# Inputs regrouped into fewer transfers, first x and last stores over two queues, in an attention and mixture-of-experts kernel

**Profile.** One profiled execution on the slowest core, in us unless ns is written; L12 is line 12 of the kernel. 1 busy time (PEld: TensorE's weight loads), 2 busy tenths in 40 slices (PEclk: granted clock), 3 DMA queues, 4 the chain that ended last, 5 costly groups with the idle time before them and its releaser, 6 DMA issues.

```text
span 83.7 us, 1310 instructions
## 1 busy us (share of the span) xinstructions
PE 78.8 (94%) x443; PEld 63.4 (76%) x443; DVE 59.0 (70%) x186; ACT 35.6 (43%) x76; POOL 21.1 (25%) x28
## 2 busy tenths in 40 slices
PE   5999799999999999999999999999999999999940
PEld 5988576686797858868887678869877588699930
DVE  0198798999699879983799869906994099178040
ACT  6005858913920486627202596327004851190000
POOL 2050609139910451060001730230003300600000
PEclk9999999999999999999999999999999999999999
DMA  0698997000000000030000000030000000300003
GB/s 20 178 222 319 330 396 321 4 4 0 8 0 0 0 0 0 0 125 12 0 0 0 0 0 0 0 125 0 0 4 8 0 0 0 125 0 0 0 8 117
DMA packets 1878, 4.87 MB, mean 58 GB/s; under 512 B 208, under 2 KB 720, under 8 KB 1744
## 3 DMA queue, kind: packets, MB, share of 16 engines
q1 hardware_dynamic: 1728, 4.52, 15.3%
q10 hardware_dynamic: 144, 0.28, 1.3%
HBM read 3.75 MB, written 1.05 MB: 57 GB/s over the span
## 4 chain that ended last, share of the span: by engine, by line
PE 83%; DMA 9%; ACT 2%; DVE 1%; DVEq 1%; issue 0%
PE ps_hid L663 8%; PE ps_hid L665 8%; PE ps_hid L664 8%; PE ps_y L718 7%; PE ps_y L720 7%; PE ps_y L719 7%; DMA w<-in_w 5%; PE ps_hid L693 4%; DMA x<-in_x 4%; PE ps_a L771 2%; PE ps_t L823 2%; PE ps_b L771 2%; PE ps_t L820 2%; PE ps_b L809 2%; PE ps_a L805 2%; PE ps_t L752 2%
## 5 line engine op out<-in xcount | busy, mean ns | idle before, releaser
L439 DVE SCALAR_TENSOR_TENSOR hid_lo<-ps_hid,unit_rest,hid_hi 128x512 fp32r<-128x512 f32 x32 | 22.5, 745 | 10.6 <-ACT hid_hi L352 10.6
L352 ACT ACTIVATE hid_hi<-ps_hid 128x512 fp32r<-128x512 f32 x32 | 16.5, 609 | 6.3 <-PE ps_hid L693 6.3
L663 PE MATMUL ps_hid<-xT_hi,w_hi 128*128 128x512 f32 x28 | 11.5, 411 | 0.2 <-DVE hid_lo L439 0.2
L665 PE MATMUL ps_hid<-xT_hi,w_lo 128*128 128x512 f32 x28 | 11.1, 396 | 0.0
L664 PE MATMUL ps_hid<-xT_lo,w_hi 128*128 128x512 f32 x28 | 11.1, 395 | 0.0
L718 PE MATMUL ps_y<-hid_hi,w_hi 128*128 128x512 f32 x24 | 10.2, 427 | 0.0
L720 PE MATMUL ps_y<-hid_lo,w_hi 128*128 128x512 f32 x24 | 9.5, 396 | 0.0
L719 PE MATMUL ps_y<-hid_hi,w_lo 128*128 128x512 f32 x24 | 9.5, 395 | 0.0
L304 POOL TENSOR_TENSOR sc_lo<-sc,sc_hi 128x512 fp32r<-128x512 f32 x4 | 5.2, 1292 | 13.4 <-ACT sc_hi L379 13.4
L374 ACT ACTIVATE route<-ps_t 128x512 fp32r<-128x512 f32 x3 | 1.8, 600 | 14.1 <-PE ps_t L783 14.1
L281 POOL TENSOR_TENSOR rstd<-var_eps,minus_half 128x4 f32<-128x4 f32 x3 | 3.0, 1009 | 15.2 <-DVE var_eps L454 15.2
(11 more groups left out here) (145 smaller groups left out, 166.2 us busy)
## 6 DMA issues: line engine op xcount, KB each, us to landing
w<-in_w SPq DMA_DIRECT2D x2, 512.0 KB, 4.8
x_byT<-in_xT SPq DMA_DIRECT2D x1, 1024.0 KB, 9.2
x<-in_x SPq DMA_DIRECT2D x1, 768.0 KB, 7.2
outT_d<-outT SPq DMA_DIRECT2D x3, 256.0 KB, 2.5
early<-in_early ACTq DMA_DIRECT2D x1, 273.5 KB, 2.8
x<-in_x SPq DMA_DIRECT2D x1, 256.0 KB, 3.1
outT_d<-outT SPq DMA_DIRECT2D x2, 128.0 KB, 2.1
late<-in_late SPq DMA_DIRECT2D x1, 184.5 KB, 4.5
```

Source lines behind the costliest of these rows:

```text
L352: act.activation(hid_hi[:, b, :], hid_bank(k), ACT.Relu).then_inc(hid_hi_ready, 1)
L439: dve.scalar_tensor_tensor(hid_lo[:, b, :], hid_bank(k), unit_rest[:, b, 0:1].bitcast(F32), hid_hi[:, b, :].bitcast(F32), ALU.max, ALU.sub ...
L663: pe.matmul(acc, w1_hi[:, w], cols(xT_hi, g), start=True, stop=False)
L665: pe.matmul(acc, w1_lo[:, w], cols(xT_hi, g), start=False, stop=False)
```

**Timings so far.**

| | us |
|---|---|
| time, median of 3 runs (lowest to highest) | 85.2 (85.0 to 85.3) |
| the profiled execution's own time | 85.54 |
| its span in the trace | 83.7 |
| TensorE busy in the span | 78.8 (94%) |
| VectorE, ScalarE, GpSimd busy | 59.0, 35.6, 21.1 |
| TensorE clock granted | 1.00 throughout (its 2.4 GHz level) |

**Computes.**

```python
xn = layernorm(x)                                   # over the 128 features
q, k, v = split(xn @ W_qkv.T + b_qkv)
M = where(i >= j, 0.99 ** (i - j), 0)               # per sequence of 256
att = (q @ k.T / sqrt(128) * M) @ v
routed = argmax(xn @ router_w.T + router_b)         # 1 of 32 experts
y_e = relu(relu(xn @ w1[e] + b1[e]) @ w2[e] + b2[e])   # hidden size 32
out = x + att + y_routed
```

**Patch.** The first 512 tokens of x are loaded as two transfers of 64 partitions, one issued by SyncE and one by ScalarE. `early` (273.5 KB) and `late` (184.5 KB) become one transfer `small`, issued by ScalarE behind its half of x and a first activation. w1's blocks 0 to 3 (QUAD = 4), 256 of its 512 KB, are a transfer of their own; blocks 4 to 7 and w2 are one (`weights`), the mask and the other x one (`later`). Each of the two last stores is split by partitions over the two queues. `rest_product` is done in two halves, the first ahead of hidden block 4 and the second in the place of the whole, and in group 0 ScalarE's `scores_hi` moves behind `evacuate_x`. What is computed is the same.

```diff
-        early = sb("early", [P, A_W])
-        late = sb("late", [P, L_W])
-        mask = sb("mask", [P, SEQ])
+        small = sb("small", [P, L_W])
+        w1_first = sb("w1_first", [P, QUAD * P])
+        weights = sb("weights", [P, (NB - QUAD) * P + NB * D])
+        later = sb("later", [P, SEQ + TOK - GT])
+        mask = later[:, 0:SEQ]
...
+        def x_tile(n, t):
+            if n == 0:
+                return x_first[:, t * P:(t + 1) * P]
+            return later[:, SEQ + (n - 1) * GT + t * P:SEQ + (n - 1) * GT + (t + 1) * P]
+        def w1_cols(w):
+            if w.stop <= QUAD * P:
+                return w1_first[:, w]
+            return weights[:, w.start - QUAD * P:w.stop - QUAD * P]
+        def w2_cols(w):
+            return weights[:, (NB - QUAD) * P + w.start:(NB - QUAD) * P + w.stop]
...
-            sp.dma_start(x[:, 0:GT], x_d[:, 0:GT]).then_inc(x0_in, 16)
+            sp.dma_start(x_first[0:P // 2], x_d[0:P // 2]).then_inc(x0_in, 16)
             sp.wait_ge(x0_in, 16)
-            sp.dma_start(w1[:], w1_d).then_inc(w1_in, 16)
-            sp.dma_start(late[:], late_d).then_inc(late_in, 16)
-            sp.dma_start(w2[:], w2_d).then_inc(w2_in, 16)
-            sp.dma_start(mask[:], mask_d).then_inc(mask_in, 16)
-            sp.dma_start(x[:, GT:], x_d[:, GT:]).then_inc(xrest_in, 16)
+            sp.wait_ge(x1_in, 16)
+            sp.dma_start(w1_first[:], w1_d).then_inc(w1_in, 16)
+            sp.dma_start(weights[:], weights_d).then_inc(weights_in, 16)
+            sp.dma_start(later[:], later_d).then_inc(later_in, 16)
             sp.dma_start(x_byT[:], xT_d).then_inc(xT_in, 16)
             for n in range(last):
                 sp.wait_ge(out_ready, n + 1)
                 sp.dma_start(cols(out_d, n), cols(outT, n)).then_inc(out_stored, 16)
             for h in range(2):
                 sp.wait_ge(half_ready, h + 1)
-                sp.dma_start(half(out_d, h), half(outT, h)).then_inc(out_stored, 16)
+                sp.dma_start(half(out_d, h)[0:P // 2], half(outT, h)[0:P // 2]).then_inc(out_stored, 16)
...
+            act.dma_start(x_first[P // 2:P], x_d[P // 2:P]).then_inc(x1_in, 16)
             act.wait_ge(ones_ready, 1)
             act.activation(warm[:], ones[:, 0:1], ACT.Relu).then_inc(warm_done, 1)
             act.wait_ge(warm_done, 1)
-            act.dma_start(early[:], early_d).then_inc(early_in, 16)
+            act.dma_start(small[:], small_d).then_inc(small_in, 16)
...
             act.wait_ge(w1_in, 16)
             w1_early, w1_rest = slice(0, W1_ENDS[0] * P), slice(W1_ENDS[0] * P, E * H)
-            act.activation(w1_hi[:, w1_early], w1[:, w1_early], ACT.Copy).then_inc(w1_hi_ready, 1)
+            act.activation(w1_hi[:, w1_early], w1_cols(w1_early), ACT.Copy).then_inc(w1_hi_ready, 1)
             act.wait_ge(xT_late_ready, 1)
             act.activation(xT_hi[:, first(1)], xk_first[1], ACT.Copy).then_inc(xT_hi_ready, 1)
             act.wait_ge(setup_mm, 2)
             act.activation(lean_b[:], set_up_late[:, 0:1], ACT.Copy).then_inc(rowb_ready, 1)
-            act.wait_ge(late_in, 16)
-            act.activation(b1_hi[:], late[:, L_B1:L_UNIT], ACT.Copy).then_inc(b1_ready, 1)
-            act.activation(unit_hi[:], late[:, L_UNIT:L_W], ACT.Copy).then_inc(b1_ready, 1)
-            act.activation(b2_parts[:], late[:, L_B2:L_B1], ACT.Copy).then_inc(b2_hi_ready, 1)
-            act.activation(w1_hi[:, w1_rest], w1[:, w1_rest], ACT.Copy).then_inc(w1_hi_ready, 1)
+            act.activation(b1_hi[:], small[:, L_B1:L_UNIT], ACT.Copy).then_inc(b1_ready, 1)
+            act.activation(unit_hi[:], small[:, L_UNIT:L_W], ACT.Copy).then_inc(b1_ready, 1)
+            act.activation(b2_parts[:], small[:, L_B2:L_B1], ACT.Copy).then_inc(b2_hi_ready, 1)
+            act.wait_ge(weights_in, 16)
+            act.activation(w1_hi[:, w1_rest], w1_cols(w1_rest), ACT.Copy).then_inc(w1_hi_ready, 1)
             act.wait_ge(u_ready, 1)
             evacuate_keys(0)
             evacuate_route(0)
-            act.wait_ge(w2_in, 16)
             w2_early, w2_late = slice(0, W2_ENDS[0] * D), slice(W2_ENDS[0] * D, NB * D)
-            act.activation(w2_hi[:, w2_early], w2[:, w2_early], ACT.Copy).then_inc(w2_hi_ready, 1)
+            act.activation(w2_hi[:, w2_early], w2_cols(w2_early), ACT.Copy).then_inc(w2_hi_ready, 1)
             for g in range(NG):
                 n = g + 1
                 for b in range(QUAD):
                     hidden_hi(g, b)
                 if g == 0:
-                    act.activation(w2_hi[:, w2_late], w2[:, w2_late], ACT.Copy).then_inc(w2_hi_ready, 1)
+                    act.activation(w2_hi[:, w2_late], w2_cols(w2_late), ACT.Copy).then_inc(w2_hi_ready, 1)
                     value_hi(0)
                     act.wait_ge(rest_mm, 1)
                     act.activation(rest_out[:], ps_t[:, 0:1], ACT.Copy).then_inc(rest_ready, 1)
                     act.activation(rest_back[:], ps_t[:, 0:1], ACT.Copy, scale=-1.0).then_inc(rest_ready, 1)
-                    scores_hi(0)
                 if g < last:
                     evacuate_x(n)
-                if g > 0:
-                    scores_hi(g)
+                scores_hi(g)
                 for b in range(QUAD, NB):
                     hidden_hi(g, b)
                 if g < last:
                     evacuate_route(n)
                     value_hi(n)
                     evacuate_keys(n)
+            for h in range(2):
+                act.wait_ge(half_ready, h + 1)
+                act.dma_start(half(out_d, h)[P // 2:P], half(outT, h)[P // 2:P]).then_inc(late_stored, 16)
+            act.wait_ge(late_stored, 32)
...
             dve.wait_ge(x0_in, 16)
+            dve.wait_ge(x1_in, 16)
             norm_stats_first(0)
...
-            dve.wait_ge(early_in, 16)
-            dve.tensor_tensor(bqk[:], early[:, A_BQ:A_BK], early[:, A_BK:A_K], ALU.mult).then_inc(bqk_ready, 1)
+            dve.wait_ge(small_in, 16)
...
-            dve.wait_ge(late_in, 16)
             top_logits(0, 0)
...
-            dve.wait_ge(xrest_in, 16)
+            dve.wait_ge(later_in, 16)
...
-            def rest_product():
-                wait(pe, unit_ready, 1)
-                wait(pe, w2_hi_ready, 2)
-                for b in range(NB):
+            def rest_product(q):
+                if q == 0:
+                    wait(pe, unit_ready, 1)
+                wait(pe, w2_hi_ready, q + 1)
+                for b in range(q * QUAD, (q + 1) * QUAD):
                     part = pe.matmul(ps_t[:, 0:2], w2_hi[:, b * D:(b + 1) * D], unit_rest[:, b, :],
                                      start=b == 0, stop=b == NB - 1)
-                part.then_inc(rest_mm, 1)
+                if q == 1:
+                    part.then_inc(rest_mm, 1)
...
-            pe.wait_ge(early_in, 16)
-            wq, wk = early[:, A_Q:A_BQ], early[:, A_K:A_ROW]
-            pe.matmul(set_up[:, S_G:S_U], wk, early[:, A_Q:A_BK], start=True, stop=True)
-            pe.matmul(set_up[:, S_U:S_C], wq, early[:, A_BK:A_ROW], start=True, stop=True).then_inc(setup_mm, 1)
+            pe.wait_ge(small_in, 16)
...
+                if g == 0:
+                    rest_product(0)
                 hidden(g, 4)
                 hidden(g, 5)
                 if g == 0:
-                    rest_product()
+                    rest_product(1)
                 hidden(g, 6)
...
-        "in_x": xs.reshape(TOK // P, P, D).transpose(1, 0, 2).reshape(P, TOK),
+        "in_x": x_rows[:, 0:GT],
         "in_xT": xs.reshape(TOK, D).T,
-        "in_early": np.concatenate([np.eye(P, dtype=np.float32), wq, b[0:D, None], b[D:2 * D, None], wk, rows_w],
-                                   axis=1),
-        "in_late": np.concatenate([np.broadcast_to(rows_b, (P, VW)), ranks, expert_gates(), b2,
-                                   np.concatenate([b1] * Q), b1.reshape(NB, P).T], axis=1),
-        "in_w1": np.asarray(L0_ffn_weights1).transpose(1, 0, 2).reshape(D, E * H),
-        "in_w2": np.asarray(L0_ffn_weights2).reshape(NB, P, D).transpose(1, 0, 2).reshape(P, NB * D),
-        "in_mask": decay_mask(),
+        "in_small": np.concatenate([np.eye(P, dtype=np.float32), wq, b[0:D, None], b[D:2 * D, None], wk, rows_w,
+                                    np.broadcast_to(rows_b, (P, VW)), ranks, expert_gates(), b2,
+                                    np.concatenate([b1] * Q), b1.reshape(NB, P).T], axis=1),
+        "in_w1": w1[:, 0:QUAD * P],
+        "in_weights": np.concatenate([w1[:, QUAD * P:], w2], axis=1),
+        "in_later": np.concatenate([decay_mask(), x_rows[:, GT:]], axis=1),
```

More of the change, by code:

```diff
@@ L54 @@
 A_W = A_ROW + VW
-L_ROW = 0
+L_ROW = A_W
 L_DESC = L_ROW + VW
@@ L89, in wait, with build @@
         eng.wait_ge(sem, value)
-def build(nc, x_d, xT_d, early_d, late_d, w1_d, w2_d, mask_d, out_d):
+def build(nc, x_d, xT_d, small_d, w1_d, weights_d, later_d, out_d):
     with ExitStack() as ctx:
@@ L101, in sem @@
             return ctx.enter_context(nc.semaphore(name))
-        early = sb("early", [P, A_W])
```

(66 more changed lines are left out.)

**Estimate beforehand.** TensorE, busy from 24 to 80 us, was taken to bound the kernel through its start, the gaps until 24 us and the last store. 0.25 - 0.2 - 0.2 - 0.2 = -0.35 us gave 84.9 us, range 84.3 to 85.7.

**Effect.** The kernel now needs 0.57% more time.

The changed kernel took 85.86 us (median of 20, 85.06 to 86.95) against 85.13 us (84.96 to 85.99, also 20). The ratio is 1.0057, 95% interval 1.0034 to 1.008: it is slower, by about half a microsecond (0.7 us between the medians). Each ratio leaves out a kernel's executions that lie over 1.5% above its fastest, here five of the changed kernel at 86.53 to 86.95 us.

A forecast was written before the change was run, and what follows sets the result against it.

The forecast's parts named there:

- the term of -0.2 us at the end: Last stores: two halves side by side land about 0.2 us earlier, since halving 256 KB had saved 0.4 us.
- The start: Up to TensorE's first hidden blocks at 9.30 us: set-up starts near 6.1, first hidden blocks about 0.25 us later.
- two terms: First inputs before the set-up: 0.4 us for issue behind a half of x, about 0.6 for 184.5 KB more.
- The rival case: First inputs share DMA engines, land near 6.9 us; sum +0.4, time 85.6 us; slower was given 0.27.
- The wait for w1: ScalarE's 0.74 us idle before 8.29 us should vanish with 256 KB instead of 512 KB ahead.
- slack: Before the first hidden blocks: 0.74 us from the w1 wait swallows most of the set-up's 1.0 us delay.
- The gaps: TensorE's idle times until 24 us: two savings of 0.2 us each, before hidden block 4 and the row products.
- Half of the rest product in the idle time before hidden block 4: TensorE idled 0.19 us before hidden block 4; half of the rest product fits there, -0.2 us.
- the copy of xT ahead of the scores' high part: Row products at 21.36 us waited for ScalarE's copy of xT; with it first they go about 0.2 us earlier.
- +0.25, -0.4 and -0.2: Forecast changes in us: start +0.25, two gaps of -0.2 each, last stores -0.2; sum -0.35.

**Why the prediction was wrong.**

It forecast 84.9 us, 0.3 below the 85.2 of before; the kernel took 85.86, slower by 0.57% in the ratio, about 0.5 us (0.7 us between the medians), and outside the range, which ended at 85.7.

**The main cause: two queues made the last stores slower.** The prediction reasoned that a transfer of 256 KB lands in 2.5 us and one of 128 KB in 2.1, so that two halves of 64 KB side by side would land 0.2 us earlier. Measured, the tail, from the start of the last combine (VectorE's last addition into the output) to the end of the span, grew from 3.07 to 3.49 us. Put into the kernel before with nothing else, the split stores made it slower by 0.84% (0.58 to 1.09%), 0.7 us, with a tail of 3.85 us; taken out of the changed kernel, the tail fell from 3.49 to 2.9 us and the fastest execution from 85.06 to 84.36. The tail was 3.49 to 3.85 us in all six traces with split stores and 3.07 and 2.9 in the two with whole ones, so this cost is there in every trace. The step that failed is the extrapolation from size, the term of -0.2 us at the end: it took the transfer to be limited by bytes, and the term was +0.42. With two queues each issue took longer (493 to 846 ns, against 333 to 418 on one), the second pair therefore started about 0.2 us later, and a landing of half as many bytes took as long or longer (2.1 to 2.8 us against 1.9 to 2.2). Why the issues take longer was not separated: each of them was made beside another and covered 64 partitions instead of 128, and no run changed one of the two alone; an issue by SyncE alone, while the inputs came in, took 0.60 us too. The Trainium skill says in "DMA: Bandwidth & Descriptors", section "Issuing engines are not separate DMA queues", that transfers begun by different engines run on the same 16 DMA engines and that issuing from several saves only the issuing time. The traces agree that the transfers win nothing, and here the issuing time was not saved either.

The first x shows the same: its halves were issued side by side in 0.57 and 0.58 us, where the whole took 0.38, and both had landed when VectorE started at 3.82 against 3.85 before. The split gained 0.03 us and moved the issue of the first inputs from 2.26 to 2.88.

**The start: the arrival was right, its effect was not.** The set-up was forecast near 6.1 us and began at 6.14, partly by luck, as two terms missed in opposite directions: the inputs were issued 0.62 us later where 0.4 was allowed, and their 184.5 KB more took 0.4 us where 0.6 was reckoned (3.2 us from issue to landing, not 2.8). The rival case, the inputs landing near 6.9 us, did not come about. The wait for w1 was forecast to vanish and fell from 0.74 to 0.25 us. The first hidden blocks were forecast 0.25 us later and came 0.20 earlier, because the set-up does not have a fixed length. From its first product to the first hidden blocks it was 4.15 us in the trace of before, 2.96 in that of the changed kernel, 4.55 with the stores put back. The two matmuls of the first set-up product took 0.49 us in the changed kernel's and 0.80 in the other two, and the steps behind them were up to twice as long: the durations of TensorE's upper and lower level (2.4 and 1.2 GHz), while the granted clock read 1.00. The kernel before with only its last stores split has the same start as the kernel before; in its trace the first product took 0.49 us and the stretch 3.78. So of the 1.19 us by which the stretch shrank, about 0.4 is the level, which differs between executions of one and the same start, and about 0.8 is slack that the later arrival used up, where the prediction had 0.74. The prediction treated a stretch that ran partly at the lower level as a constant.

The times spread as well: the executions of the changed kernel reach from 85.06 to 86.95 us, most of before from 84.96 to 85.3. Two kernels with the larger first inputs fell into two groups: with the stores put back 84.36 to 85.27 and 85.80 to 86.07, with only ScalarE's order changed 85.25 to 85.50 and 86.38 to 86.68. The one trace taken from an upper group has its first hidden blocks at 10.57 us, 1.5 later than the changed kernel's; that all slow executions have such a start is likely and not shown. That the idle time before the set-up (0.8 to 1.4 us) brings it about was argued and not shown either: two more matmuls on ones filled it, and the median was 86.1, not lower. What decides the level in a given execution stays open. The Trainium skill says in "TensorE: Matmul & The Clock Gate", section "What's actually happening", that the number of slow matmuls at a kernel's start varies from run to run; the traces here agree: the first set-up product took 0.49 us in five of them and 0.80 in three.

**A wait that the prediction left out.** It counted what lands earlier (w1's first half) and not what lands later (its second). w1's blocks 4 to 7 came with w2 in 768 KB; ScalarE, which does its work in order, stood 2.23 us before them until 11.69, with the keys and the route of the first group behind, and the first gates came at 13.90 instead of 13.29, or 0.81 us later as counted from the first hidden blocks. With the keys and the route moved ahead of that wait, and nothing else, the gates started at 13.02; with the 768 KB cut in two, at 12.73, and the ratio was 1.0033 (1.0011 to 1.0056). So this cost is real in that trace, about 0.7 us at the last combine. But it is not there in every execution, since the 768 KB landed anywhere from 10.1 to 11.7 us: in two other traces with ScalarE's order as changed (the stores put back; two more matmuls on ones) the first gates came 3.98 and 3.99 us after the first hidden blocks, as in the kernel before (3.99), and not 4.80. What it is worth over many executions is not settled: cutting the transfer moved the ratio from 1.0057 to 1.0033, with overlapping intervals, and the medians of all executions from 0.9 to 0.3% above the kernel before. The same regrouping brought the next tokens about 0.5 us later (their statistics began at 13.88 instead of 13.38), as they now came with the mask in one transfer; with the gates early again, that is what held the kernel (the last combine came 66.4 us behind those statistics in each of the three traces of the changed kernel's variants with early gates).

**The gaps: right in size.** Half of the rest product in the idle time before hidden block 4, and the copy of xT ahead of the scores' high part, were forecast at 0.2 us each; from the first gates to the first attention product the stretch shrank from 10.64 to 10.20 us, 0.44. The kernel before has 10.64 in a second trace too (its last stores split), and the changed kernel 10.24 in two others (the stores put back; two more matmuls on ones). Of the 0.44, 0.26 had been won by the transposes of the next x (from 5.85 to 5.59 us behind the gates) and 0.18 behind them. No run took the two edits alone.

**The sum.** Forecast were +0.25, -0.4 and -0.2. The traces have -0.20 at the start, +0.81 at the wait left out, -0.44 in the gaps, -0.09 behind them and +0.42 at the end, together +0.50, the difference of the spans. Without the stores' +0.42 the rest comes to +0.08, about nothing. With the stores put back alone the kernel's times fell into two groups: the ratio of the lower six to the kernel before was 0.9986 (0.996 to 1.0013), about nothing as well, while the median of all twelve stayed 0.5 us above it. So the stores are worth as much as the half microsecond of the ratio, and the uneven start and, in some executions, the wait for the 768 KB lie on top of it.

**What to carry to other kernels.**

Halving a small store over two queues is not halving its time: look whether the issue or the landing limits it, and try it alone, as it cost the kernel before 0.7 us of 85. Before merging transfers, ask for each piece in it which in-order engine waits for it and what stands behind that wait; a piece needed early belongs in a transfer of its own, or its wait behind the urgent work. A stretch at the start of a kernel that was measured once is not a constant: take several traces before counting on 0.3 us of slack in it.

**What the runs showed of the hardware.**

Issues of 64 partitions from two engines at the same moment took 0.57 and 0.58 us for the first x and 0.49 to 0.85 us for the last stores, against 0.33 to 0.42 us for the same data in 128 partitions from one. While the inputs came in, an issue by SyncE alone took up to 0.68 us. The last stores landed 1.9 to 2.2 us after issue with 128 KB each and 2.1 to 2.8 us with 64 KB each, two at once. TensorE's products in the set-up took 0.49 or 0.80 us in two traces whose instructions are the same up to the last stores, with the granted clock at 1.00 in both. The landing of one and the same transfer of 768 KB took 5.9, 6.9, 7.2 and 7.5 us in four traces with the same transfers around it.
